# Moving a cycle's side jobs behind its first two scores and exponentials

## The chip, the cores and the metric

The kernel runs on one core of one Trainium2 chip. The metric is the device time of one execution in microseconds (us); lower is better. The core's engines run their own instruction streams, each in order, and meet through semaphores: TensorE (PE, matmuls into PSUM), VectorE (DVE), ScalarE (ACT), GpSimd (POOL) and SyncE (SP, which only issues DMAs here).

## The reference

Two transformer layers with adaptive layer norm run over 4 x 1024 tokens of 128 channels. Layer 0 is a latent attention with 16 heads, causal, and a linear layer whose operands are rounded to a 6-bit grid. Layer 1 is a 16-head causal attention with rotary embedding, and a product-key expert layer. Cut to its frame:

```python
h = _layernorm(x) * (1 + ca) + sa
x = x + ga * _L0_attn_ref(h, ...)      # 16 heads, causal softmax
h = _layernorm(x) * (1 + cb) + sb
x = x + gb * _L0_ffn_ref(h, ...)       # quantised linear layer
h = _layernorm(x) * (1 + ca) + sa      # second set of modulations
x = x + ga * _L1_attn_ref(h, ...)      # rope, 16 heads, causal softmax
h = _layernorm(x) * (1 + cb) + sb
x = x + gb * _L1_ffn_ref(h, ...)       # 8 heads x top 8 of 32 x 32 experts
```

The change lies in the two attentions and in the work that is interleaved with them.

## The kernel before

Both attentions and the linear layer are one program of five instruction streams, the function `blocks`, called the long program here. The expert layer follows it. The program is cut by hand into cycles, and every engine walks through the same list of cycles in its own loop `for cycle in range(FIRST, LAST)`.

- Eight phases (two layers times four batch rows) have four quads each, a quad being four heads of one batch row, and a quad has nine units (`UNITS`), each a 512-column piece of the causal score matrix of each of the four heads. One cycle is one unit: 32 x 9 = 288 cycles have scores. Below, c0 to c8 is the place of a cycle in its quad.
- In a cycle TensorE computes four scores (line L1479, one per head), each into one of three PSUM banks (`SCORES = 3`), so a score waits for the exponential three scores earlier. ScalarE takes the exponentials (L1197) into `probs`, and TensorE weighs the values with them one cycle later (`weigh`, L1499).
- The row maxima that the exponentials need are found ahead: 13 cycles before a quad begins its "forms" start, two to a cycle (`form_one`, matmuls at L1422 after causal masks at L1408). VectorE reduces each form to its row maxima (L976).
- Everything else is a side job, laid out by hand over the cycles: `turn_x` (L1534, four transposes of normalised input, read by ScalarE's `modulate`, L1237), `project_two` (L1541 and L1542, the queries or keys, read by `products`, L1267), `project_values` (L1549, read by `values`, L1291), `turn_linear` and `linear` (L1558, L1567), `turn_y` and `project_y` (L1577, L1587), `turn_max` at c6 (L1439, read by VectorE) and `turn_out` at c2 (L1448, the quad's output, which VectorE's `divide` reads at L1049 and L1056). In 30 of the cycles that still have forms there is a `turn_out`.
- Side jobs and forms share four PSUM banks as a ring of two places of two banks. Each job takes the next place, so it may start only when the reader of the job two before it has finished. `free(job)` in TensorE's stream is that wait, and `READ` and `JOB` hold, from the order of `ring_jobs`, which count of which reader it needs. With one side job S in a cycle the order on the ring is S, first form, second form: S waits for the reader of the last cycle's first form, the first form for that of its second form, and the second form for the reader of S. With two side jobs the first form waits for the reader of the first of them, and the second form for that of the second.

Before the change, TensorE's order in a cycle is: side jobs, scores 0 and 1, first form, scores 2 and 3, second form, `weigh` of the cycle before. ScalarE's order is: the readers of side jobs, four exponentials with the small jobs `copy_out` (at c1 and c4, after the second exponential) and `store_max` (at c7, likewise), then the norms and the splitting of projections into parts, which later side jobs need. VectorE's is: its readers of side jobs, the two maxima, then the rest.

Of the kernel before, what the change touches and what calls it, by code (L numbers as in the profile page):

```python
# [30 lines left out]
QH = 4  # L31
# [239 lines left out]
NU = len(UNITS)  # L271
SHARED_UNIT = 2
PHASES = 2 * B
QUADS = PHASES * NG
PHASE = NG * NU
CYCLES = QUADS * NU
# [15 lines left out]
COPY_SLOT = (QH * 4 + 1, QH + 1)  # L292
STORE_SLOT = QH * (TURN_CYCLE + 1) + 1
# [43 lines left out]
def rope(s):  # L337

    return s >= B


def chunk_step(s):

    return 7 if rope(s) else 5


def project_steps(cycle):

    for s in range(PHASES):
        base = PHASE * (s - 1) - 3 if s else FIRST  # L350
        for u in range(CHUNKS):
            step = cycle - base - chunk_step(s) * u
            if 0 <= step < 16:
                yield s, u, step


def s_high(s, w):

    return S_Q + w + (2 if rope(s) else 0)


def s_rest(s, w):

    return s_high(s, w) + 2
# [71 lines left out]
def read_count(*key):  # L436

    return READ[JOB[key]][1]
# [12 lines left out]
def max_rows(parity):  # L451

    at = (PARTS * PARTS - SIX) * DH if parity else KROWS
    return slice(at, at + PARTS)
# [62 lines left out]
def blocks(nc, d, k):  # L517
# [10 lines left out]
    with ExitStack() as ctx:  # L528
# [3 lines left out]
        def sem(name):  # L532
            return ctx.enter_context(nc.semaphore(name))
# [63 lines left out]
        e_taken = sem("e_taken")  # L597
# [77 lines left out]
        with nc.Block() as block:  # L675
# [515 lines left out]
            def _(act):  # L1191
                def exp(n):
                    act.wait_ge(scored, n + 1)
                    unit = n // QH
                    if n % QH == 0 and unit >= 3:
                        act.wait_ge(summed, unit - 1 if (unit - 3) % NU == SHARED_UNIT else unit - 2)
                    nc.scalar.activation(probs[:, n % PBUF, :], score[n % SCORES], ACT.Exp,  # L1197
                                         scale=float(DH) ** -0.5).then_inc(exped, 1)

                def copy_out(quad, half):  # L1200
                    act.wait_ge(summed, NU * quad + (NU if half else SHARED_UNIT + 1))
                    if quad and not half:
                        act.wait_ge(ring_full, JOB["out", quad - 1] + 1)
                    nc.scalar.activation(out_sb[:, half * CH:(half + 1) * CH], out_ps, ACT.Copy).then_inc(out_ready, 1)  # L1204

                def store_max(quad):
                    act.wait_ge(ring_dve, read_count("max", quad))
                    for parity in range(2):
                        dst = qop[quad % OPS][max_rows(parity), parity * (QH // 2):(parity + 1) * (QH // 2), :]
                        half = MAXROWS // 2  # L1210
                        act.dma_start(dst.rearrange("a i (t q) -> a (i t) q", q=P),
                                      max_t[parity * half:(parity + 1) * half, :]).then_inc(max_in, 16)
# [117 lines left out]
                def h_take(c):  # L1330
# [3 lines left out]
                    nc.scalar.activation(h3_t[:, h_cols(c)], ring(job, 0), ACT.Identity, bias=bias_c,  # L1334
                                         scale=scale_c).then_inc(ring_act, 1)

                for cycle in range(FIRST, LAST):
                    quad, c = cycle // NU, cycle % NU
                    for s, u, step in project_steps(cycle):
                        if step == S_X:  # L1340
                            modulate(s, u)
                        if step == S_Q:
                            products(s, u, 0)
                        if step == S_K and rope(s):
                            products(s, u, 1)
                        if step == S_V:
                            values(s, u)
                    for i, step in linear_steps(cycle):
                        if step == L_TURN:
                            linear_turned(i)  # L1350
                        if step == L_MUL and i:
                            linear_update(i)
                    for b, u, step in out_steps(cycle):
                        if step == O_TURN:
                            y_turned(b, u)
                        if step == O_MUL:
                            y_update(b, u)
                    if cycle == -LEAD:
                        take_turned()
                        act.wait_ge(op_clear, OPS * (QH + QH // 2))  # L1360
                        act.wait_ge(stored_first[1], STORES * CHUNKS)
                        load_operands(act, 0, 1)
                        take_products()
                    for h in range(QH):
                        if 0 <= cycle < CYCLES:
                            exp(QH * cycle + h)
                        if QH * c + h == STORE_SLOT and -1 <= quad < QUADS - 1:
                            store_max(quad + 1)
                        if QH * c + h == COPY_SLOT[1] and 1 <= quad <= QUADS:
                            copy_out(quad - 1, 1)  # L1370
                        if QH * c + h == COPY_SLOT[0] and 0 <= quad < QUADS:
                            copy_out(quad, 0)
                    for s, u, step in project_steps(cycle):
                        if step == S_NORM:
                            project_norm(s, u)
                        for w in range(2):
                            if step == s_high(s, w):
                                high_part(s, u, w)
                            if step == s_rest(s, w):
                                mid_part(s, u, w)  # L1380
                    for i, step in linear_steps(cycle):
                        if step == L_NORM and i:
                            linear_norm(i)
                    if cycle in H_TURN:
                        h_take(H_TURN[cycle])

            @block.tensor
            def _(pe):
# [201 lines left out]

                for cycle in range(FIRST, LAST):
                    quad, c = cycle // NU, cycle % NU
                    for s, u, step in project_steps(cycle):
                        if step == S_X:
                            turn_x(s, u)
                        if step == S_Q and rope(s):
                            project_two("q", s, u, k.w_q1[:, 0, :], k.w_q1[:, 1, :])
                        if step == S_Q and not rope(s):
                            project_two("q", s, u, k.w_q0[:, :], k.w_k0[:, :])
                        if step == S_K and rope(s):  # L1600
                            project_two("k", s, u, k.w_k1[:, 0, :], k.w_k1[:, 1, :])
                        if step == S_V:
                            project_values(s, u)
                    for i, step in linear_steps(cycle):
                        if step == L_TURN:
                            turn_linear(i)
                        if step == L_MUL and i:
                            linear(i)
                    for b, u, step in out_steps(cycle):
                        if step == O_TURN:  # L1610
                            turn_y(b, u)
                        if step == O_MUL:
                            project_y(b, u)
                    if cycle == -LEAD:
                        turn_experts()
                    if cycle == 0:
                        pe.wait_ge(e_taken, 2)
                    if c == TURN_CYCLE and -1 <= quad < QUADS - 1:
                        turn_max(quad + 1)
                    if c == OUT_CYCLE and 1 <= quad <= QUADS:  # L1620
                        turn_out(quad - 1)
                    if cycle == FIRST_OUT:
                        turn_first()
                    if cycle in H_TURN:
                        turn_h(H_TURN[cycle])
                    for h in range(2 if 0 <= cycle < CYCLES else 0):
                        scores(QH * cycle + h)
                    ahead, pair = (cycle + LEAD) // NU, (cycle + LEAD) % NU
                    if 0 <= ahead < QUADS:
                        form_one(ahead, 2 * pair)  # L1630
                    for h in range(2 if 0 <= cycle < CYCLES else 0):
                        scores(QH * cycle + 2 + h)
                    if 0 <= ahead < QUADS:
                        form_one(ahead, 2 * pair + 1)
                    if 1 <= cycle <= CYCLES:
                        weigh(cycle - 1)
# [670 lines left out]
```

## Time and profile before

| what | value |
|---|---|
| time of three runs, median (lowest to highest) | 1629.83 us (1629.81 to 1633.75) |
| profiled execution, its own time | 1637.84 us |
| its span, first to last instruction | 1636.1 us |
| cycles 0 to 287 in it | about 102 to 1178 us |
| mean granted TensorE clock over the span | 0.881 |
| PE, DVE, ACT, POOL busy over the span | 84%, 79%, 56%, 31% |

The rows shown below are of the profiled execution. Times are in us from the span's start, durations in us. A number in square brackets is the time for which the engine was idle just before that row, and behind the arrow stands what ended that wait. Consecutive instructions of one line are merged, with their count behind an x. A matmul's row lasts until its modelled end; the next matmul can start before, so what a group of matmuls costs the stream is the distance from its start to the next group's start.

### The profile page before, as it was taken

To read this page: it belongs to the slowest core of one execution; us is meant where nothing else is said; L and a number is where in the kernel's file an instruction comes from. 1 tells how busy PE (TensorE), PEld (TensorE's weight loads), DVE (VectorE), ACT (ScalarE), POOL (GpSimd) and SP (SyncE) were. 2 spreads that over 40 slices of the span, in tenths; PEclk is the share of its full clock that TensorE was granted. 3 is DMA by queue.
4 is the path that set the end of the run, shared out by engine and by line. 5 is a ranking of instruction groups with operands and counts; after the bars stand their busy time and mean duration, and the time that the engine had idled before them with its cause. 6 is when DMAs were issued, how large, how long until landed. Compare 5 with 4: busy or idle time off the path is not lost. (4 is left out here: it accounts for less than half of the span.)

```text
span 1636.1 us, 46781 instructions
## 1 busy us (share of the span) xinstructions
PE 1369.0 (84%) x19078; PEld 638.3 (39%) x19078; DVE 1291.1 (79%) x4153; ACT 909.3 (56%) x1702; POOL 513.3 (31%) x954
## 2 busy tenths in 40 slices
PE   4679999999989999988999999999844776778667
PEld 2323333233323323332333333333323655566656
DVE  1288887796887778687776867787489999999996
ACT  2137777667766766775676766677741322333222
POOL 4314334444543555444343333232400000000000
PEclk9569999899999999998999999999976766777668
DMA  6444114012300231221022122010000000000000
GB/s 150 143 129 146 50 42 146 31 45 87 105 31 31 89 100 48 73 96 39 30 89 89 59 89 89 31 60 2 2 1 3 3 10 11 10 10 4 10 11 16
DMA packets 76469, 90.29 MB, mean 55 GB/s; under 512 B 9165, under 2 KB 56598, under 8 KB 75806
## 3 DMA queue, kind: packets, MB, share of 16 engines
q1 hardware_dynamic: 71786, 84.86, 16.2%
q8 instruction: 151, 2.47, 0.6%
q10 hardware_dynamic: 4468, 2.43, 0.5%
q14 instruction: 64, 0.52, 0.1%
HBM read 46.62 MB, written 39.86 MB: 53 GB/s over the span
## 5 line engine op out<-in xcount | busy, mean ns | idle before, releaser
L1197 ACT ACTIVATE probs<-psum 128x512 f32<-128x512 f32 x1152 | 613.4, 602 | 241.8 <-PE psum L1479 239.2
L976 DVE TENSOR_REDUCE neg_two<-psum 128x2 f32<-128x1024 f32 (+3 forms) x480 | 499.8, 1079 | 107.9 <-PE psum L1422 104.0
L1479 PE MATMUL psum<-qop,kop 112*128 112x512 bf16 (+7 forms) x1536 | 371.7, 337 | 27.6 <-ACT probs L1197 26.2
L887 POOL TENSOR_SCALAR_AFFINE_SELECT probs<-probs 128x256 f32<-128x256 f32 (+1 forms) x640 | 229.2, 365 | 350.2 <-ACT probs L1197 333.0
L1499 PE MATMUL psum<-probs,vop 128*32 128x512 f32 (+3 forms) x3072 | 319.9, 512 | 7.9 <-ACT out_sb L1204 3.7
L976 DVE TENSOR_REDUCE neg_max<-psum 128x2 f32<-128x768 f32 (+3 forms) x224 | 195.0, 915 | 108.1 <-PE psum L1422 107.7
L1422 PE MATMUL psum<-kop,qop 48*128 48x512 bf16 (+3 forms) x1536 | 235.9, 346 | 5.0 <-DVE neg_two L976 2.6
L1479 PEld LDWEIGHTS psum<-qop,kop 112*128 112x128 bf16 (+1 forms) x1536 | 110.1, 99 | 247.6 <-ACT probs L1197 134.4
L2205 PE MATMUL psum<-x_wts,x_hot_a 64*64 64x16 f16 x7168 | 100.1, 194 | 101.3 <-issue 79.1
L2205 PEld LDWEIGHTS psum<-x_wts,x_hot_a 64*64 64x64 f16 x7168 | 94.7, 145 | 109.3 <-issue 85.3
L1408 PE MATMUL psum<-mask_a,ident 64*64 64x128 bf16 (+1 forms) x2048 | 92.5, 226 | 34.5 <-DMA kop<-k_products 13.8
L1499 PEld LDWEIGHTS psum<-probs,vop 128*32 128x32 f32 x3072 | 74.1, 109 | 120.2 <-issue 83.1
L1408 PEld LDWEIGHTS psum<-mask_a,ident 64*64 64x64 bf16 x2048 | 43.6, 108 | 164.5 <-issue 75.4
L1422 PEld LDWEIGHTS psum<-kop,qop 48*128 48x128 bf16 x1536 | 59.2, 94 | 106.8 <-issue 67.4
L1950 DVE FIND_INDEX8 x_ids<-x_top,x_sim 128x8 uint16<-128x32 f32 x512 | 82.7, 186 | 0.0
L1831 POOL TENSOR_TENSOR X<-X,x_yg 128x512 f32<-128x512 f32 x7 | 13.2, 1883 | 202.4 <-DVE x_yg L2022 202.4
L2166 PE MATMUL psum<-h_t,key_in_t 128*64 128x256 f32 x512 | 61.7, 387 | 6.2 <-ACT x_gel L1860 6.2
L1819 POOL TENSOR_TENSOR x_prob<-x_expd,x_total 128x256 f32<-128x256 f32 x8 | 6.8, 846 | 185.6 <-DVE x_total L2004 185.6
L2246 PE MATMUL psum<-key_out,x_gel 64*128 64x128 f32 x1024 | 62.7, 283 | 2.2 <-DVE x_gel L2038 2.2
L2246 PEld LDWEIGHTS psum<-key_out,x_gel 64*128 64x128 f32 x1024 | 61.2, 197 | 3.2 <-DVE x_gel L2038 2.3
L1267 ACT ACTIVATE h_t<-psum 128x1024 f32<-128x1024 f32 x24 | 24.6, 1024 | 56.0 <-PE psum L1542 56.0
L798 POOL TENSOR_TENSOR h_t<-h_t,p_parts 128x512 f32<-128x512 f32 x32 | 36.9, 1155 | 54.8 <-ACT p_parts L1279 54.8
(253 smaller groups left out, 1620.7 us busy)
## 6 DMA issues: line engine op xcount, KB each, us to landing
q_products<-p_parts SPq DMA_DIRECT2D x28, 384.0 KB, 3.4
k_products<-p_parts SPq DMA_DIRECT2D x28, 384.0 KB, 3.8
qop<-q_products SPq DMA_DIRECT2D x64, 144.0 KB
kop<-k_products SPq DMA_DIRECT2D x62, 144.0 KB
qop<-q_products SPq DMA_DIRECT2D x64, 96.0 KB
kop<-k_products SPq DMA_DIRECT2D x62, 96.0 KB
q_products<-p_parts SPq DMA_DIRECT2D x14, 256.0 KB, 3.0
k_products<-p_parts SPq DMA_DIRECT2D x14, 256.0 KB, 3.9
```

The lines of the kernel that those rows point to most:

```text
L798: nc.gpsimd.tensor_tensor(x, x, parts[w][:, 0, :], ALU.subtract).then_inc(rest_ready, 1)
L887: nc.gpsimd.affine_select(out=block_of, in_=block_of, compare_op=ALU.is_ge, fill=0.0, base=0, pattern=[[0, block_of.shape[1]], [1, P]], ch ...
L976: ins = nc.vector.tensor_reduce(dst, ring_pair(job)[:, :, at:at + len(pairs) * w] .rearrange("p b (i k) -> p b i k", k=w), AX.X, ALU.max, ...
L1197: nc.scalar.activation(probs[:, n % PBUF, :], score[n % SCORES], ACT.Exp, scale=float(DH) ** -0.5).then_inc(exped, 1)
L1408: nc.tensor.matmul(ring(job, parity)[queries, x + keys.start:x + keys.stop], k.ident16[rows, rows], k.mask_a[rows, keys.start + shift:keys ...
L1422: last = nc.tensor.matmul(ring(job, parity)[:, at + n * w:at + (n + 1) * w], q[product_rows(h), place(h), t * P:(t + 1) * P], key[product_ ...
L1479: last = nc.tensor.matmul(score[n % SCORES][:, at:at + wide], kop[quad % OPS][rows, place(h), key * P:(key + 1) * P], qop[quad % OPS][rows ...
L1499: last = nc.tensor.matmul(out_ps[32 * h:32 * h + 32, x:x + wide], vop[quad % 2][:, key, h, :], probs[:, n % PBUF, at:at + wide], start=(ke ...
L1950: ins = nc.vector.max_index(out=ids[:, side, l, :], in_max=top[:, side, l, :], in_values=sim[w % 2][:, n, side, h, :])
L2166: ins = nc.tensor.matmul(act_bank(use)[q * EA:(q + 1) * EA, i * COLS:(i + 1) * COLS], k.key_in_t[:, DOT_ROWS * m + i, :], tokens[:, q, :, ...
L2205: ins = nc.tensor.matmul(sum_bank(w, 2 * pair + j)[q * EA:(q + 1) * EA, s * EB:(s + 1) * EB], hot_a[rows, col // NEAR, :, col % NEAR], wts ...
L2246: ins = nc.tensor.matmul(k.bank[bank][:, j * C:(j + 1) * C], gel[w % 2][half, b, j * P:(j + 1) * P], k.key_out[half, b, :], start=(b == 0) ...
```

## The change

In TensorE's stream the two first scores of a cycle, with the one-off wait of cycle 0, move from behind the side jobs to the head of the cycle. In ScalarE's stream the first two exponentials, with `copy_out` and `store_max`, which belong to the second of them, move to the head of the cycle too, in front of the readers of side jobs. The other two exponentials stay where they were. No instruction is added or removed, the ring order and VectorE's, GpSimd's and SyncE's streams stay.

```diff
+                def exponentials(cycle, slots):
+                    quad, c = cycle // NU, cycle % NU
+                    for h in slots:
+                        if 0 <= cycle < CYCLES:
+                            exp(QH * cycle + h)
+                        if QH * c + h == STORE_SLOT and -1 <= quad < QUADS - 1:
+                            store_max(quad + 1)
+                        if QH * c + h == COPY_SLOT[1] and 1 <= quad <= QUADS:
+                            copy_out(quad - 1, 1)
+                        if QH * c + h == COPY_SLOT[0] and 0 <= quad < QUADS:
+                            copy_out(quad, 0)
+
                 for cycle in range(FIRST, LAST):
                     quad, c = cycle // NU, cycle % NU
+                    exponentials(cycle, range(2))
                     for s, u, step in project_steps(cycle):
                         if step == S_X:
                             modulate(s, u)
...
-                    for h in range(QH):
-                        if 0 <= cycle < CYCLES:
-                            exp(QH * cycle + h)
-                        if QH * c + h == STORE_SLOT and -1 <= quad < QUADS - 1:
-                            store_max(quad + 1)
-                        if QH * c + h == COPY_SLOT[1] and 1 <= quad <= QUADS:
-                            copy_out(quad - 1, 1)
-                        if QH * c + h == COPY_SLOT[0] and 0 <= quad < QUADS:
-                            copy_out(quad, 0)
+                    exponentials(cycle, range(2, QH))
...
                 for cycle in range(FIRST, LAST):
                     quad, c = cycle // NU, cycle % NU
+                    if cycle == 0:
+                        pe.wait_ge(e_taken, 2)
+                    for h in range(2 if 0 <= cycle < CYCLES else 0):
+                        scores(QH * cycle + h)
                     for s, u, step in project_steps(cycle):
                         if step == S_X:
                             turn_x(s, u)
...
-                    if cycle == 0:
-                        pe.wait_ge(e_taken, 2)
                     if c == TURN_CYCLE and -1 <= quad < QUADS - 1:
                         turn_max(quad + 1)
...
-                    for h in range(2 if 0 <= cycle < CYCLES else 0):
-                        scores(QH * cycle + h)
                     ahead, pair = (cycle + LEAD) // NU, (cycle + LEAD) % NU
```

## Rows read from the trace of the kernel before

**Rows 1.** Windows: busy time per engine, TensorE clock granted, in four stretches.
```profile
102.00:1178.00 1076.00, 1004.26 (x8736) 362.92 (x8734) 827.18 (x1251) 750.44 (x1441) 448.92 (x867) 0.97 0.20 66
170.40:198.30 27.90, 27.77 (x270) 9.50 (x267) 23.28 (x31) 19.99 (x38) 9.00 (x24) 1.00 0.14 45
338.02:353.18 15.16, 12.32 (x115) 3.72 (x112) 14.78 (x25) 9.53 (x19) 7.26 (x9) 1.00 0.03 10
354.60:358.00 3.40, 3.40 (x16) 0.46 (x14) 3.08 (x7) 1.22 (x4) 0.00 (x0) 0.50 0.00 0
```
**Rows 2.** TensorE's waits from 102 to 1178 us: total, times, longest.
```profile
PE psum L1479 <- ACT probs L1197: 26.2, 60, 1.7
PE psum L1408 <- DMA kop<-k_products: 13.8, 4, 4.7
```
**Rows 3.** Timeline of a c2 cycle without projections, and the next cycle's start.
```profile
176.51 1.09 PE L1448 MATMUL psum<-ident,out_sb 128*128 128x128 f32 x8
177.44 0.60 PE L1479 MATMUL psum<-qop,kop 75*128 75x256 bf16 x4
177.64 0.36 DVE L1049 RECIPROCAL recip<-psum 128x32 f32<-128x32 f32 x1 [0.94 <-PE psum L1448]
177.98 0.39 PE L1422 MATMUL psum<-kop,qop 48*128 48x512 bf16 x2
178.04 0.42 DVE L1056 TENSOR_TENSOR Y<-psum,recip 128x256 f32<-128x256 f32 x1
...
178.85 0.39 PE L1422 MATMUL psum<-kop,qop 48*128 48x512 bf16 x2
...
180.17 0.61 PE L1479 MATMUL psum<-qop,kop 75*128 75x512 bf16 x2
...
180.60 1.09 ACT L1197 ACTIVATE probs<-psum 128x512 f32<-128x512 f32 x2 [0.67 <-PE psum L1479]
```
**Rows 4.** Timeline of a c4 cycle that projects queries.
```profile
514.95 1.12 PE L1541 MATMUL psum<-p_ht,w_q 128*128 128x512 f32 x2
...
516.97 1.02 ACT L1267 ACTIVATE h_t<-psum 128x1024 f32<-128x1024 f32 x1 [1.82 <-PE psum L1542]
...
518.54 0.39 PE L1479 MATMUL psum<-qop,kop 112*128 112x512 bf16 x1 [0.35 <-ACT probs L1197]
518.85 0.62 ACT L1204 ACTIVATE out_sb<-psum 128x512 f32<-128x512 f32 x1
518.86 0.24 PE L1408 MATMUL psum<-mask_a,ident 64*64 64x128 bf16 x4
...
519.61 0.64 PE L1499 MATMUL psum<-probs,vop 128*32 128x512 f32 x4 [0.18 <-ACT out_sb L1204]
```
**Rows 5.** Timeline of a c6 cycle with values and turned maxima.
```profile
526.49 1.16 PE L1549 MATMUL psum<-w_v,p_ht 128*128 128x128 f32 x8
...
527.69 0.60 ACT L1291 ACTIVATE V<-psum 128x512 f32<-128x512 f32 x1 [1.65 <-PE psum L1549]
...
528.34 0.30 PE L1408 MATMUL psum<-mask_a,ident 64*64 64x128 bf16 x8 [0.20 <-ACT V L1291]
```
**Rows 6.** Timeline of a c1 cycle with `turn_x`.
```profile
540.90 0.66 PE L1534 MATMUL psum<-ident,p_xn 128*128 128x128 f32 x4
...
541.59 0.78 ACT L1237 ACTIVATE p_ht<-psum,mod_c 128x512 f32<-128x512 f32 x1 [0.41 <-PE psum L1534]
...
543.23 0.30 PE L1408 MATMUL psum<-mask_a,ident 64*64 64x128 bf16 x8
```
**Rows 7.** Timeline of c4 and c6 cycles beside the quantised linear layer.
```profile
344.49 0.24 PE L1408 MATMUL psum<-mask_a,ident 64*64 64x128 bf16 x4 [1.12 <-DVE neg_two L976]
...
352.13 0.23 PE L1439 MATMUL psum<-ident,max_parts 128*96 128x128 bf16 x1 [1.32 <-DVE neg_max L976]
...
353.24 0.30 PE L1408 MATMUL psum<-mask_a,ident 64*64 64x128 bf16 x8 [0.44 <-DVE neg_max L976]
```
**Rows 8.** Timeline of a cycle of the last quad, where no forms are left.
```profile
1168.31 0.39 PE L1479 MATMUL psum<-qop,kop 112*128 112x512 bf16 x1 [0.52 <-ACT probs L1197]
```

## The prediction

> **What bounds the kernel now.** I read the page first: TensorE is busy for most of the span, VectorE next, and the chain of waits that ended last lies in the expert layer, which this change does not touch. So I took windows. In the long program TensorE is busy 1004 of 1076 us, ScalarE 750 and VectorE 827; in one quad without projections TensorE is busy 27.77 of 27.90 us at the full clock [rows 1]. There the order of its stream alone sets the pace, and 32 such quads would take 893 us. The other 183 us are side jobs, stalls, and stretches at the lower clock level.
>
> Then I read TensorE's waits. The longest group is scores that wait for exponentials, 26.2 us in 60 waits; then come four waits of a first form for operands that a DMA loads, 13.8 us [rows 2]. The change aims at the first group. The timelines show where it comes from: in a cycle that projects queries ScalarE reads the projection (1.02 us) before its exponentials, so score 3, which needs the bank of exponential 0, stands for 0.35 us, and `weigh` stands for 0.18 us more because `copy_out` is late [rows 4]. Not all of the 26.2 us is of this kind. Four waits behind the norms for the linear layer, of up to the 1.7 us that [rows 2] gives as the longest, and seven shorter ones behind the norms for the projections come from ScalarE's work at the end of the cycle before, which the change leaves where it is; I put them at 11 us (an estimate), so that what the change can remove is about 15 us.
>
> **What the change adds.** Nothing new is executed; every cost is a wait that moves. TensorE's four scores, two forms and side jobs keep their lengths, and the two scores cost 0.54 us wherever they stand (177.44 to 177.98 [rows 3]). But the ring has only two places. The first two scores stood between a side job and the forms, and gave its reader 0.54 us of cover. Now they stand ahead of it. So each side job's reader has to finish within what is left: one form and two scores if it is alone in its cycle, nothing but the second side job if there are two. And ScalarE's reader now also waits for two exponentials. I go by kinds of cycle, with the second form's start, counted from the cycle's start.
>
> c2, plain. `turn_out` starts at 0, VectorE's `divide` ends at 178.46, that is 1.95 later, and the second form starts at 2.34 [rows 3]: 0.39 of slack. After the change `turn_out` starts at 0.54, `divide` ends at 2.49, and the second form, which needs it, starts some 0.05 us behind that (the delay between a reader's end and the form: 528.29 to 528.34 [rows 5]), at 2.54 instead of 2.34. Loss 0.20 us. Of the 30 such cycles four also project queries, four stand a few cycles ahead of the DMA waits of [rows 2], which swallow the loss, and six lie in the stretches below. Sixteen are left: 16 x 0.20 = 3.2 us. The bounds are 0 (if reading and forming overlap better than the rows say) and 0.54 each, 8.6 us.
>
> Queries and keys. `products` ends 3.04 us behind the projection's start (516.97 + 1.02 - 514.95 [rows 4]); after the change at 0.54 + 3.04 = 3.58, so the second form starts at 3.63. It started at 518.86, which is 3.91. Gain 0.28, and 0.18 more where the copy was late: 0.46 at c4, 0.28 for the others that are alone in their cycle.
>
> Queries beside `turn_out` (c2 of the four rope phases). Now the first form itself waits for `products`: it starts at 3.63, where the two side jobs end at 0.54 + 1.82 + 0.87 (estimates from the spacing of [rows 4] and of [rows 3]) = 3.23 or so. Loss about 0.38.
>
> Values beside `turn_max` (c6, seven cycles). The first form waited 0.20 for `values` and started at 528.34, 1.85 behind the cycle's start [rows 5]. After, `values` starts at 0.54 + 1.20 = 1.74, ends at 2.34, the form starts at 2.39. Loss 0.54. The same holds for two cycles in which `project_y` stands beside `turn_max`: 1.1 us.
>
> `turn_x` at c1. ScalarE starts exponential 0 at 0.43 and two take 1.09 (180.17, 180.60 [rows 3]), the copy 0.62 [rows 4], `modulate` 0.78 [rows 6]; in a row that is 2.92, and some 0.2 less where ScalarE's instructions overlap. The second form stood at 543.23, 2.33 behind the start [rows 6]; now at 2.7 to 2.97, less the waits of about 0.3 that go. Loss 0.1 to 0.4; I take 0.25. Where `turn_x` stands at c3 or c8 there is no copy, and loss and gain cancel.
>
> Sum for projections: in each of the four rope phases 0.46 + 0.28 + 0.28 + 0.18 (values at c4, the copy) - 0.54 - 0.25 - 0.38 = 0.03 gained, nothing; in each of three phases of layer 0, 0.46 + 0.28 - 0.54 = 0.20 gained, 0.6 us.
>
> Beside the linear layer VectorE, not TensorE, sets the pace: busy 14.78 of 15.16 us from `divide` on [rows 1], with TensorE waiting 1.12 us at c4 and 1.32 us at c6 for it [rows 7]. There the whole 0.54 us by which `turn_out` comes later delays VectorE, and with it the form at c4. `turn_linear` at c1 costs 0.25 like `turn_x`. Four times 0.79 = 3.2 us; and two earlier stretches of the same kind, without a DMA wait behind them, 2 x 0.54 = 1.1 us. The waits at c6 look as if the two scores could fill them. They can't shorten anything: the turned maxima start at 352.13, but the form behind them waits for VectorE again, until 353.24 [rows 7], and that maximum ends when it did.
>
> The last two quads have no forms left, so nothing waits for the ring's readers; four score waits like the 0.52 of [rows 8] go: 2.0 us gained.
>
> SyncE's and GpSimd's streams don't change. The two DMAs of `store_max` are issued earlier in a cycle if at all, and the next quad's first score, which needs them, comes two cycles later. The four waits for loaded operands end a fixed time after a projection's last part is stored; losses just ahead of them are hidden, gains too.
>
> Total: 3.2 + 1.1 + 3.2 + 1.1 - 0.6 - 2.0 = 6.0 us slower. The profiled execution would go from 1637.84 to 1643.8 us. It lies 8 us over the median of the runs, so the forecast is 1629.8 + 6.0 = 1635.8, some 1636 us.
>
> The Trainium skill (Perfetto Trace Analysis, section Optimizing Tensor Performance) says that independent groups of matmuls should rotate through different PSUM banks, so that one's evacuation overlaps the next one's matmuls. Taken as it stands it speaks against the change: the scores use other banks than the ring and are the independent work that covered the evacuation. By it each of the c2 cycles loses the whole 0.54 us of cover, by the rows only the 0.20 that exceed the slack. That is rival C below.
>
> **The rivals.** B: it does what it says and the ring takes nothing back. All 15 us of the removable waits go: 1615 us. It needs readers to end 0.2 us (c2) to 0.54 us (c6) earlier than the rows have them. For it speaks that TensorE waits for the ring's readers in few rows now; against it that `divide` has only 0.39 us of slack where 0.54 are taken.
>
> C: the cover is lost in full, and the clock follows. Sixteen c2 cycles lose 0.54, 5.4 us more than forecast. The waits at c4 beside the linear layer grow from 1.12 to 1.9 us. Behind the waits of 1.32 and 0.44 us [rows 7] the granted clock stood at 0.50 for the next 3.4 us [rows 1], the 1.2 GHz level; a new stretch like that behind each of four waits costs half its length, 4 x 1.7 us. 1636 + 5.4 + 6.8 = 1648 us. Against it: while VectorE sets the pace a slower TensorE costs little. It decides if the clock falls behind each of the longer waits at c4.
>
> D: nothing to be measured. The waits only change places: 1630 us. This is so if slack at c2 and c6 is 0.2 us better than I read and the gains at queries are as small as 0.2.
>
> **How the numbers follow.** Chances: the forecast 0.50 (its own range 1630 to 1641), B 0.12, C 0.20, D 0.18. The range reaches half way to B and to C's end, 1621 to 1648 us. A difference under 0.3% (4.9 us) is about what measuring this kernel can't tell from none. Faster by more than that: B and a little of the forecast, 0.14. Within: D and 0.22 of the forecast, 0.40. Slower: the rest of the forecast, 0.26, and C, 0.46.
>
> **What would show it.** In the changed kernel's profile the scores' waits for exponentials should fall from 26 us to about 12. In return the second form (L1422) of c2 should wait for VectorE's `divide` by 0.2 us in each quad, and masks (L1408) should wait for ScalarE's V, h_t and p_ht by some 0.3 to 0.7 us. The quad of [rows 1] should take 28.1 instead of 27.9 us. The forecast is wrong if that quad is as long as before, if waits for the ring's readers come to less than 5 us, or if the stretches at half clock grow or shrink by more than 10 us.

## The result

The changed kernel takes 1621.96 us (median of 20 runs) beside 1633.26 us for the kernel before on the same chip: a ratio of 0.9938, 95% interval 0.9925 to 0.9951, so 8 to 12 us faster. The forecast was 6 us slower. The time is just inside the range, but on the side of "faster", which had 0.14. The profiled execution took 1622.29 us, with a span of 1620.6 us.

The windows first: the changed kernel's long program, over as many matmuls as [rows 1] has.

```profile
102.00:1164.00 1062.00, 991.88 (x8736) 362.05 (x8734) 821.99 (x1251) 755.60 (x1441) 444.85 (x867) 0.97 0.20 67
1058.00:1085.92 27.92, 27.75 (x267) 9.61 (x265) 23.30 (x31) 20.09 (x39) 7.56 (x21) 1.00 0.14 44
```

The stretch is 14 us shorter. The granted clock is the same 0.97. TensorE's idle time is 1062.00 - 991.88 = 70.1 us; it was 1076.00 - 1004.26 = 71.7. So the idle time hardly fell: 12.4 of the 14 us came out of *busy* time, as the profile models the matmuls' ends, with the same 8736 matmuls. The second line is a quad without projections: its period is 27.92 us now. Worked out from the cycles of such a quad, it was 27.88 before; 28.1 were forecast.

TensorE's waits in the same stretch (total, times, longest):

```profile
PE psum L1484 <- ACT probs L1197: 13.2, 22, 1.7
PE psum L1413 <- DMA kop<-k_products: 12.9, 4, 3.6
...
PE psum L1413 <- ACT V L1291: 4.4, 7, 0.6
PE psum L1413 <- ACT p_ht L1237: 4.1, 7, 0.8
PE psum L1413 <- ACT l_turned L1300: 2.5, 4, 0.6
PE psum L1427 <- ACT p_ht L1237: 2.3, 7, 0.3
PE psum L1427 <- ACT h_t L1267: 2.0, 8, 0.3
```

Scores wait 13.2 us for exponentials instead of 26.2 [rows 2], close to the 12 forecast. In the 81 cycles in which ScalarE reads a side job they waited 12.5 us before and do not wait at all now; the 13 us in the other cycles stay. Masks and forms now wait for the ring's readers on ScalarE, some 15 us in the rows shown, as the forecast said (under 5 us would have spoken against it). By the waits alone nothing is gained. What was wrong lies in the timelines. First a plain c2, the counterpart of [rows 3]:

```profile
175.59 0.61 PE L1484 MATMUL psum<-qop,kop 75*128 75x256 bf16 x4
...
175.93 0.91 PEld L1453 LDWEIGHTS psum<-ident,out_sb 128*128 128x128 f32 x8
...
176.04 1.04 PE L1453 MATMUL psum<-ident,out_sb 128*128 128x128 f32 x8
...
177.01 0.39 PE L1427 MATMUL psum<-kop,qop 48*128 48x512 bf16 x2
177.12 0.36 DVE L1049 RECIPROCAL recip<-psum 128x32 f32<-128x32 f32 x1 [1.34 <-PE psum L1453]
...
177.51 0.42 DVE L1056 TENSOR_TENSOR Y<-psum,recip 128x256 f32<-128x256 f32 x1
...
177.98 0.10 PEld L1427 LDWEIGHTS psum<-kop,qop 48*128 48x128 bf16 x2 [0.32 <-DVE Y L1056]
177.99 0.39 PE L1427 MATMUL psum<-kop,qop 48*128 48x512 bf16 x2
```

`turn_out` starts 176.04 - 175.59 = 0.45 us behind the cycle's start, not 0.54, and its eight transposes take 1.04 us, not 1.09. `divide` ends at 177.93, 2.34 behind the start (forecast 2.49), and the second form stands at 2.40 (forecast 2.54; before 2.34). Next a c4 with queries, the counterpart of [rows 4], and behind it the one row of before that [rows 4] lacks, the projection's weight load:

```profile
511.64 0.61 PE L1484 MATMUL psum<-qop,kop 75*128 75x512 bf16 x2
511.87 0.41 PEld L1546 LDWEIGHTS psum<-p_ht,w_q 128*128 128x128 f32 x2
...
512.09 1.02 PE L1546 MATMUL psum<-p_ht,w_q 128*128 128x512 f32 x2
...
512.95 1.02 PE L1547 MATMUL psum<-p_ht,w_q 128*128 128x512 f32 x2
...
514.00 1.02 ACT L1267 ACTIVATE h_t<-psum 128x1024 f32<-128x1024 f32 x1 [0.36 <-PE psum L1547]
...
514.40 0.61 PE L1484 MATMUL psum<-qop,kop 75*128 75x512 bf16 x2
...
515.08 0.11 PEld L1413 LDWEIGHTS psum<-mask_a,ident 64*64 64x64 bf16 x4 [0.57 <-ACT h_t L1267]
515.08 0.24 PE L1413 MATMUL psum<-mask_a,ident 64*64 64x128 bf16 x4
```

```profile
514.95 0.30 PEld L1541 LDWEIGHTS psum<-p_ht,w_q 128*128 128x128 f32 x2 [0.41 <-issue]
```

Before, the weight load began with its matmul (514.95 both) and the projection's halves stood 515.91 - 514.95 = 0.96 us apart. Now the load begins 0.22 us ahead, beside the second score, and the halves stand 512.95 - 512.09 = 0.86 apart. With the start at 0.45, `products` ends 515.02 - 511.64 = 3.38 us behind the cycle's start; 3.58 were forecast. The mask behind the scores starts with the end of `products`, almost without a gap in the matmuls. The two last scores run in one piece, where [rows 4] has a wait of 0.35 between them. The values at c6 show the same:

```profile
522.00 0.61 PE L1484 MATMUL psum<-qop,kop 75*128 75x512 bf16 x2
...
522.45 1.05 PE L1554 MATMUL psum<-w_v,p_ht 128*128 128x128 f32 x8
...
523.54 0.60 ACT L1291 ACTIVATE V<-psum 128x512 f32<-128x512 f32 x1
...
524.19 0.30 PE L1413 MATMUL psum<-mask_a,ident 64*64 64x128 bf16 x8 [0.63 <-ACT V L1291]
```

The projection takes 1.05 us (1.16 in [rows 5]), `values` starts at 1.54 (forecast 1.74), and the form at 2.19 (forecast 2.39).

Last a stretch beside the linear layer, the counterpart of [rows 7], with VectorE's scaling (L1084), GpSimd's addition (L845) and ahead of it GpSimd's clearing of what the causal mask hides in the exponentials (L887), and behind it the rows of the same place before:

```profile
335.19 0.77 POOL L887 TENSOR_SCALAR_AFFINE_SELECT probs<-probs 128x256 f32<-128x256 f32 x2
...
337.54 0.90 POOL L887 TENSOR_SCALAR_AFFINE_SELECT probs<-probs 128x256 f32<-128x256 f32 x2 [1.58 <-ACT probs L1197]
...
338.40 1.27 POOL L845 TENSOR_TENSOR X<-X,l_update 128x512 f32<-128x512 f32 x1
...
339.30 0.41 DVE L1084 TENSOR_SCALAR l_scale<-l_amax 128x16 f32<-128x16 f32 x1
...
342.22 0.24 PE L1413 MATMUL psum<-mask_a,ident 64*64 64x128 bf16 x4 [0.83 <-DVE neg_two L976]
```

```profile
338.84 1.87 POOL L887 TENSOR_SCALAR_AFFINE_SELECT probs<-probs 128x256 f32<-128x256 f32 x4 [1.07 <-ACT probs L1197]
...
340.67 1.26 POOL L845 TENSOR_TENSOR X<-X,l_update 128x512 f32<-128x512 f32 x1
...
341.01 0.95 DVE L1084 TENSOR_SCALAR l_scale<-l_amax 128x16 f32<-128x16 f32 x1
```

The wait at c4 fell from 1.12 to 0.83 us, where the forecast let the form come 0.54 us later. The scaling takes 0.41 us instead of 0.95: in both kernels it ends about 0.03 us behind GpSimd's addition. Counted from the end of the `weigh` ahead of the c2 (333.88 us, and 335.95 before), VectorE comes to the scaling 0.36 us later than before (5.42 instead of 5.06) and the addition begins 0.20 us earlier (4.52 instead of 4.72); together VectorE stands there some 0.55 us less. The addition is earlier because two of the four clearings ahead of it now follow exponentials at the head of the cycle.

A cycle's length, from the end of one `weigh` to the end of the next, gives the whole list. Medians over cycles at the full clock, in us; the last column is the run with one score ahead, told of below.

| cycle (count) | before | after | forecast change | change | one ahead |
|---|---|---|---|---|---|
| c4 with queries (7) | 6.09 | 5.36 | -0.46 | -0.73 | 5.72 |
| c0 with queries (3) | 5.23 | 4.77 | -0.28 | -0.46 | 4.67 |
| c5, c3 with keys (4, 4) | 5.46, 4.80 | 4.99, 4.33 | -0.28 | -0.47 | 4.90, 4.11 |
| c4 with values (4) | 4.83 | 4.47 | -0.18 | -0.36 | 4.47 |
| c6, values and `turn_max` (7) | 4.43 | 4.77 | +0.54 | +0.34 | 4.56 |
| c2, queries and `turn_out` (4) | 5.42 | 5.64 | +0.38 | +0.22 | 5.42 |
| c1 with `turn_x` (4) | 4.07 | 4.27 | +0.25 | +0.20 | 3.81 |
| c3, c8 with `turn_x` (7, 3) | 3.23, 3.89 | 3.13, 3.79 | 0 | -0.10 | 2.73, 3.40 |
| c2 plain (16) | 3.65 | 3.72 | +0.20 | +0.07 | 3.61 |
| c4 beside the linear layer (4) | 4.78 | 4.49 | +0.54 | -0.29 | 4.66 |

### The profile page after: what moved, and what is told of

Same layout as the page of the kernel before. It is cut to its first block and busy times, and to the rows that moved or that the text cites. A ratio compares the mean times of both kernels' runs of the same rounds, so it can differ in the third digit from the quotient of the medians.

```text
span 1620.6 us, 46781 instructions
## 1 busy us (share of the span) xinstructions
PE 1354.9 (84%) x19078; PEld 636.3 (39%) x19078; DVE 1286.0 (79%) x4153; ACT 915.3 (56%) x1702; POOL 509.2 (31%) x954
## 5 line engine op out<-in xcount | busy, mean ns | idle before, releaser
L1197 ACT ACTIVATE probs<-psum 128x512 f32<-128x512 f32 x1152 | 620.2, 601 | 324.5 <-PE psum L1484 321.8
L1484 PE MATMUL psum<-qop,kop 112*128 112x512 bf16 (+7 forms) x1536 | 365.0, 338 | 13.7 <-ACT probs L1197 13.2
L887 POOL TENSOR_SCALAR_AFFINE_SELECT probs<-probs 128x256 f32<-128x256 f32 (+1 forms) x640 | 227.1, 363 | 352.7 <-ACT probs L1197 340.1
L1484 PEld LDWEIGHTS psum<-qop,kop 112*128 112x128 bf16 (+1 forms) x1536 | 101.3, 98 | 285.1 <-ACT probs L1197 165.3
L1836 POOL TENSOR_TENSOR X<-X,x_yg 128x512 f32<-128x512 f32 x7 | 13.2, 1884 | 200.7 <-DVE x_yg L2027 200.7
L1049 DVE RECIPROCAL recip<-psum 128x32 f32<-128x32 f32 x31 | 11.1, 357 | 56.1 <-PE psum L1453 56.1
```

The source lines that it names most:

```text
L887: nc.gpsimd.affine_select(out=block_of, in_=block_of, compare_op=ALU.is_ge, fill=0.0, base=0, pattern=[[0, block_of.shape[1]], [1, P]], ch ...
L1484: last = nc.tensor.matmul(score[n % SCORES][:, at:at + wide], kop[quad % OPS][rows, place(h), key * P:(key + 1) * P], qop[quad % OPS][rows ...
```

## The experiments

Eight kernels, each against the kernel before on the same chip.

**The two halves alone.** e1 takes the changed kernel and gives ScalarE its old order; e2 gives TensorE its old order.

```diff
 e1, ScalarE
-                    exponentials(cycle, range(2))
...
-                    exponentials(cycle, range(2, QH))
+                    exponentials(cycle, range(QH))
 e2, TensorE
-                    for h in range(2 if 0 <= cycle < CYCLES else 0):
-                        scores(QH * cycle + h)
                     for s, u, step in project_steps(cycle):
...
                         turn_h(H_TURN[cycle])
+                    for h in range(2 if 0 <= cycle < CYCLES else 0):
+                        scores(QH * cycle + h)
```

> TensorE's half alone: two scores stand ahead of the side jobs, but ScalarE still reads side jobs before its first exponential. Theory R (the two halves need each other; score 3 needs exponential 0's bank): in a cycle with queries or keys the reader ends about 3.4 us behind the cycle's start and exponential 0 about 4.0, where score 3 could start at about 3.0, so about 1 us is lost, 0.5 to 1 us in each of some 70 cycles whose side job ScalarE reads: 35 to 60 us over the kernel before, 1668 to 1693 us. Rival T (the order on TensorE is what gains): faster than before by about 8 to 10 us, 1622 us.

Measured: 1653.99 us, ratio 1.0135 (1.0108 to 1.0161). TensorE's largest wait:

```profile
PE psum L1483 <- ACT probs L1197: 49.3, 75, 1.7
```

The direction is right and the size was put too high. Scores wait 49.3 us instead of 26.2, and they do so in 53 of the 81 cycles in which ScalarE reads a side job (36 before, none in the changed kernel). The cycles at the full clock sum to +20.8 us.

> ScalarE's half alone: its first two exponentials stand ahead of the readers of side jobs, but on TensorE the scores stand behind the side jobs as before. Theory R: the reader now waits for two exponentials that can only start after the side job; the second form waits 0.5 to 0.9 us for it in some 70 cycles, less about 0.3 us of score waits that go: 25 to 45 us over the kernel before, 1657 to 1677 us. Rival S (the exponentials' place alone frees the banks of the scores): 1615 to 1622 us.

Measured: 1700.32 us, ratio 1.0418 (1.0393 to 1.0444), more than expected. Forms wait for readers that now stand behind exponentials, whose scores in turn stand behind the side jobs:

```profile
PE psum L1427 <- ACT h_t L1267: 13.9, 11, 1.9
PE psum L1413 <- ACT V L1291: 13.7, 11, 1.4
PE psum L1484 <- ACT probs L1197: 12.6, 22, 1.7
PE psum L1413 <- ACT h_t L1267: 12.4, 11, 1.3
```

The cycles at the full clock cost 40 us; the rest fell in cycles with a stretch at half clock. It follows that each half alone loses and the gain needs both: TensorE's order makes the exponentials early enough to stand ahead of the reader, and ScalarE's keeps the next scores from waiting for the reader.

**How many scores ahead.** `range(2)` at the head of the cycle, and the rest behind the side jobs, become `scores_ahead(cycle)` on both engines. e3 has 0 where the changed kernel's cycles were longer than before, e4 has 1 everywhere, and e5 the best number for each kind of cycle, read from the traces of those.

```diff
-                    exponentials(cycle, range(2))
+                    exponentials(cycle, range(scores_ahead(cycle)))
 e3
+    if c == OUT_CYCLE:
+        return 2 if "linear" in jobs else 0
+    if c == TURN_CYCLE:
+        return 0 if "v" in jobs or "y" in jobs else 2
+    if c == 1:
+        return 0 if "x" in jobs or "linear_turn" in jobs else 2
+    return 2
 e4
+    return 1
 e5
+    if c == TURN_CYCLE:
+        return 1 if "y" in jobs or "y_turn" in jobs else 0
+    if c == 4 and ("q" in jobs or any(step == L_ADD for i, step in linear_steps(cycle))):
+        return 2
+    return 1
```

> Old order in the kinds of cycle that lost in the changed kernel's profile (c2 but for the linear layer's; c6 with values or the last projection; c1 with turned input), new order elsewhere. Theory R (the gain is a sum over cycles of fixed kind, losses 0.07 to 0.34 us each): the losses of about 7 us come back, 1622 - 7 = 1615 us, ratio to before about 0.989. Rival K (the measured gain is fewer stretches at half clock, not cycles): no difference from the changed kernel, ratio 0.994, and the cycles at full clock as long as there.

Measured: 1614.34 us, ratio 0.9896 (0.9878 to 0.9914). In the traces the cycles at the full clock sum to 4.7 us less than the changed kernel's, where 7 were forecast, so rival K falls.

> One score and one exponential stand ahead of the side jobs instead of two. Theory R: the side job starts about 0.23 instead of 0.45 us behind the cycle's start and its reader waits for one exponential less, so the form behind it waits less: c6 with values loses about 0.1 instead of 0.34, c2 nothing instead of 0.07, c1 with turned input gains 0.3 instead of losing 0.2, and cycles with queries keep at least their 0.72; 6 to 8 us under the changed kernel, 1614 to 1616 us, ratio 0.989. Rival H (the gain comes in proportion to what stands ahead): half of the gain, 1628 us, ratio 0.997.

Measured: 1614.25 us, ratio 0.9908 (0.9882 to 0.9933), the six runs between 1607.01 and 1625.03 us. The total came out as said, but not each of its terms, so part of that is luck: c4 with queries gained 0.37 us over the kernel before and not at least 0.72, which costs 2.5 us over seven cycles, and c3 and c8 with `turn_x`, of which nothing was said, gained 0.4 us more than in the changed kernel, 3.9 us over ten.

> The number of scores and exponentials ahead is chosen for each kind of cycle: none at c6 unless an output projection's job stands there, two at c4 where queries are projected or the linear layer's parts are added, one everywhere else. From the lengths of the cycles in the traces so far, against the run with one ahead everywhere (1614.3 us): seven c4 with queries at 5.37 instead of 5.72 us (-2.5), seven c6 with values at 4.43 instead of 4.56 (-0.9), four other c6 at 3.50 instead of 3.72 (-0.8), four c4 beside the linear layer at 4.49 instead of 4.66 (-0.7). Theory R (each kind of cycle has its own best number, by when its reader ends, and the gains add up): 1609 us, ratio 0.986. Rival H (stalls and half-clock stretches between the cycles swallow what the cycles gain): 1614 us, ratio 0.990 to 0.992, the cycles themselves as short as said.

Measured: 1608.02 us, ratio 0.9853 (0.9826 to 0.9879), the fastest version here. Of the four changes two are as said: 5.36 us at c4 with queries and 4.43 at c6 with values, together 3.4 us. The other two did not come. The c4 beside the linear layer stay at 4.66 us (4.49 forecast), and of the four other c6, 3.70 to 3.73 us with one ahead, three are as long as there (3.68, 3.71 and 3.71, where 3.50 was forecast; the fourth has 3.21). At c4 the rows show why: VectorE stands as long at the scaling as in e4.

```profile
334.03 1.26 POOL L856 TENSOR_TENSOR X<-X,l_update 128x512 f32<-128x512 f32 x1
...
334.70 0.62 DVE L1095 TENSOR_SCALAR l_scale<-l_amax 128x16 f32<-128x16 f32 x1
```

In e3, with two ahead in the cycles before it too, the scaling takes 0.41 us and the c4 4.49. So the length of this c4 hangs on the numbers of the cycles ahead of it, which set when VectorE and GpSimd come to that place, and not on its own.

Against the kernel before, the cycles at the full clock sum to -18.5 us in e3, -24.3 in e4 and -27.1 in e5; the medians differ by -18.4, -18.5 and -23.3. So sums over kinds of cycle carry most of the time, but not to a microsecond: a kind has no length of its own whatever stands around it, and the time at half clock, 50 us in e4's trace and 71 in e5's, moves the total as well.

**What the early weight load is worth.** e6 is the changed kernel with `weigh` behind the next cycle's first two scores, so that side jobs stand directly behind `weigh` again. e8 is the kernel before with `weigh` ahead of the second form, so that they stand behind a form.

```diff
 e6
                     for h in range(2 if 0 <= cycle < CYCLES else 0):
                         scores(QH * cycle + h)
+                    if 2 <= cycle <= CYCLES + 1:
+                        weigh(cycle - 2)
...
-                    if 1 <= cycle <= CYCLES:
-                        weigh(cycle - 1)
 e8
+                    if 1 <= cycle <= CYCLES:
+                        weigh(cycle - 1)
                     if 0 <= ahead < QUADS:
                         form_one(ahead, 2 * pair + 1)
-                    if 1 <= cycle <= CYCLES:
-                        weigh(cycle - 1)
```

> The changed order, but weigh moves behind the next cycle's first two scores, so that side jobs stand directly behind weigh again, as in the kernel before. Theory W (the first weight load of a side job goes beside a score's matmuls, and not beside weigh's): the first query matmul starts 0.96 us ahead of the second again, not 0.86, its weight load starts with it and not 0.2 us ahead, turn_out's eight take 1.09 us and not 1.04. Rival P (the 0.1 us belong to the place in the cycle, to the bank or to what runs beside it): 0.86, 1.02 and 1.04 us stay. The whole comes out slower than the changed kernel under both, 1625 to 1650 us, since the side job's readers end 0.6 to 1 us later.

Measured: 1626.55 us in one run. Rows of a c4 with queries, and the window of the long program:

```profile
512.60 0.30 PEld L1546 LDWEIGHTS psum<-p_ht,w_q 128*128 128x128 f32 x2 [0.41 <-issue]
512.60 1.12 PE L1546 MATMUL psum<-p_ht,w_q 128*128 128x512 f32 x2
...
513.56 1.02 PE L1547 MATMUL psum<-p_ht,w_q 128*128 128x512 f32 x2
```

```profile
102.00:1167.00 1065.00, 1005.92 (x8735) 361.39 (x8734) 821.74 (x1251) 750.51 (x1441) 442.94 (x867) 0.97 0.20 66
```

The load starts with its matmul, and the halves stand 0.96 us apart, in all 22 projections of queries and keys in cycles 0 to 287; it is 0.86 in all 22 of the changed kernel, and of e1, whose ScalarE has the old order. e3 has both in one trace: 0.86 in the 18 that stand behind scores, 0.96 in the four (c2) that stand behind `weigh`. The 14 projections of values take 1.16 us in e6 as before, and 1.05 in the changed kernel. The busy time is back at 1005.92 us for one matmul fewer. So theory W holds. Its cycles also show what the prediction had really priced. Over a plain cycle of the same place in the same trace, c4 with queries costs 2.06 us more in e6 and 2.51 before: -0.45, where -0.46 was forecast. For c3 with keys it is -0.27 (forecast -0.28), c0 with queries -0.26 (-0.28), c5 with keys -0.35 (-0.28), c4 with values -0.16 (-0.18), c6 with values +0.44 (+0.54); the quad without projections is 0.13 longer (0.20). These are the forecast's numbers to within 0.1 us. Only the cycles with `turn_x` come out better than it said, by 0.1 to 0.3 us, and the c4 beside the linear layer, 4.48 us here too. Summed over its cycles at the full clock e6 is 7.7 us shorter than the kernel before, and the changed kernel 13.7. So the early load and the closer spacing are worth some 6 of the 19 us by which the forecast missed these cycles; that is rough, since `weigh` in its new place changes plain cycles as well (c1 -0.19, c2 +0.22). The stretch as a whole is 11 us shorter than before with the busy time unchanged: here it is idle time that fell, to 59.1 us, and 63 us stand at half clock instead of 75.

> The kernel before, with one edit in TensorE's stream: weigh moves ahead of the second form, so that the next cycle's side jobs stand behind a form (bf16) and no longer behind weigh (fp32); scores and exponentials stay as they were before. Theory F (a side job's fp32 weights are loaded early behind any bf16 matmul, and only another fp32 matmul ahead keeps them back): the 22 query and key projections have 0.86 us between their halves instead of 0.96, with the weight load some 0.1 us or more ahead, and turn_out's eight take 1.04 us. Rival S (it is the scores that allow it, by their shape or their place): 0.96 and 1.09 us stay. For the whole: TensorE's busy time in the long program falls from 1004 to about 1000 us under F and stays under S; the time is 1622 to 1636 us, since the second forms come up to 1.07 us later in a cycle and the ring's readers get as much more.

Measured: 1699.93 us, ratio 1.0384 (1.0333 to 1.0436). Theory F fell: 0.96 us and a load that starts with its matmul, in all 22. Behind a form the load isn't early either; of the three kinds of matmul that these runs put ahead of a projection, scores, `weigh` and forms, only scores let it be. The loss has another cause, and it was not expected: `weigh`, one form earlier, now waits for ScalarE's copies, and `turn_max` for later maxima.

```profile
PE psum L1499 <- ACT out_sb L1204: 32.1, 50, 0.7
PE psum L1439 <- DVE neg_max L976: 22.1, 26, 1.9
```

**VectorE behind GpSimd.** e7 is the kernel before with GpSimd's addition one cycle later.

```diff
-                        if step == L_UPDATE and i:
+                        if step == L_UPDATE + 1 and i:
                             add_linear(i)
```

> The kernel before, with GpSimd's addition of the linear layer's update one cycle later and nothing else changed. Theory G (VectorE's 128x16 scaling, 0.95 us there, stands until GpSimd's addition has ended): the scaling at c3 takes 0.2 to 0.4 us, and c4 in those four stretches takes 4.2 to 4.4 us instead of 4.78, some 2 us in all, unless the addition holds another small operation of VectorE a cycle later. Rival S (the scaling's length comes from something else, its operands or what precedes it on VectorE): 0.95 us and 4.78 us stay.

Measured: 1628.78 us in one run beside 1631.33; that small a step can't be told in the whole time. GpSimd's next multiplication (L899, 0.72 us) moved into the place of the addition:

```profile
338.23 0.72 POOL L899 TENSOR_TENSOR Y<-Y,mod_t 128x256 f32<-128x256 f32 x1
...
338.57 0.42 DVE L1084 TENSOR_SCALAR l_scale<-l_amax 128x16 f32<-128x16 f32 x1
```

The scaling takes 0.42 us and ends 0.04 behind the multiplication, and the c4 takes 4.36 us instead of 4.78. In the fourth such stretch GpSimd has nothing else to do, the addition stays where it was, and so do the scaling's 0.96 us and the cycle's 4.59. Theory G holds: the length is what is left of GpSimd's instruction.

## Why the prediction was wrong

**The step that failed** is the sentence "the two scores cost 0.54 us wherever they stand". 0.54 is the distance from scores to the form behind them; from scores to a side job it is 0.45. And behind scores the side job's first fp32 weights are loaded beside the second score, which takes 0.10 us off `project_two`, 0.11 off `project_values` and 0.05 off `turn_out`. So a reader ends 0.34 to 0.36 us later, not 0.54, at projections, and 0.39 at c2. e6 bears this out there: with `weigh` between scores and side job the forecast's own changes come out, to within 0.1 us.

By the forecast's terms, with the counts and changes of the table: plain c2 16 x 0.07 = +1.1 us (forecast +3.2). Projections: four rope phases at -1.37 and three of layer 0 at -0.96, together -8.4 (forecast -0.6); all eight kinds of cycle of a rope phase were put too high, by 0.05 to 0.27, and such small errors of one sign became the largest of all. The linear stretches: +0.20 for `turn_linear`, +0.09 for c2, -0.29 for c4 and -0.30 for the c1 with `linear`, four times, -1.2 (forecast +4.3). `project_y`: -0.6 where it can be read (+1.1). The tail: -3.9 (-2.0). The sum is -13.0 instead of +6.0; the two traces differ by 13.8 us over these cycles, the medians by 11.3.

**The linear stretches** failed for a reason of their own. "There the whole 0.54 us by which `turn_out` comes later delays VectorE" is wrong in its size and in what follows. `divide` ends 0.35 us later in its cycle (337.11 - 333.88 beside 338.83 - 335.95), not 0.54. And the delay does not pass through: VectorE stood 0.95 us at the scaling for GpSimd, and coming 0.36 later to an addition that begins 0.20 earlier it stood 0.41. The row was in the trace, a 128x16 operation of 0.95 us whose like takes 0.17 elsewhere, and the prediction did not ask why. The Trainium skill (SBUF — State Buffer, section "SBUF: two separate sides") says that GpSimd and VectorE's operations in a two-port mode, or with two inputs in SBUF, share a pair of ports as an exclusive lock, held for a whole instruction by whichever came first. The traces agree for this scaling: it ended 0.03 to 0.04 us behind the GpSimd instruction in every run, and lasted 0.95, 0.87, 0.62, 0.41 or 0.25 us as that left it. That the ports are the cause no run shows.

**The tail** was mis-sized: six cycles of the last quads gained 0.42 to 0.79 us each, where four waits of 0.52 [rows 8] were counted. A wait costs more than its row: it also breaks the overlap of two scores (0.39 + 0.39 alone, 0.61 as a pair).

**The range** was put wider than its own words: half way from 1636 to B's 1615 us is 1625.5, not 1621, and the measured time lies below that. Of the signs named beforehand one spoke against the forecast: the quad without projections takes 27.92 us, close to the 27.88 of before.

**Right** were the mechanism at queries and keys, the score waits that stay (13.2 us; 12 forecast), the waits for ScalarE's V and p_ht (up to 0.6 and 0.8 us), and the second form of c2 waiting for `divide`. Of the rivals, D's reason held for idle time, which moved without shrinking; B's end is nearest to the time, though not because the ring takes nothing back. C did not happen: the time at half clock in cycles 0 to 287 is 75 us before and 72 after, and no reader loses its cover in full.

**Open**: why the projection's weights are loaded early behind scores and not behind `weigh` or a form. The Trainium skill (TensorE: Matmul & The Clock Gate, section "The mechanism") has weight loads pulled ahead of running matmuls where the row groups don't conflict or the load goes to the background weight buffer, and lists the overlap from traces only where the row groups differ. The rows don't separate the cases by row groups: a load of 128 rows went beside scores of 112 rows (75 in e4), and neither beside forms of 48 nor beside `weigh` of 128. Which buffer a load goes to no row shows.

## What to carry to other kernels

The price of moving a few matmuls is the spacing to their new neighbour, not to the old one. Where the trace holds no such pair, the bound belongs in the sum's range for every place at once, since an error of 0.19 us has the same sign in each. Choose how much to pull ahead for each kind of cycle, by when the reader of its ring place ends: one score ahead in most, two or none in a few, gained more than twice what two ahead everywhere did. Price each choice with the cycles around it: a cycle beside the linear layer kept the length that the cycles ahead of it had set. And read waits together with busy time: in the changed kernel the idle time stayed at 70 us and the matmuls' busy time gave the gain.

## What the runs showed of the hardware

- A 128x128 fp32 weight load stood 0.22 us ahead of its matmul behind a score of 512 columns (18 of 22) and 0.11 behind one of 256 (4 of 22), and began with it behind `weigh` and forms; the projection's halves stood 0.86 and 0.96 us apart.
- VectorE's 128x16 scaling, 0.17 us alone, took 0.25 to 0.96 us beside a GpSimd instruction that had begun before it, and ended 0.03 to 0.04 us behind it.
